# A token tower with attention and 32 experts: setup, hand-over to the experts and filler products rearranged

### Which function is being tuned?

```python
h = sum over 4 vocabulary ranges of (take(emb_i, ids) @ proj_i.T where the id is in range i)   # 256 wide
h = h + attention(layernorm(h))        # 16 heads of 16, causal, a linear bias by distance
# experts: x = layernorm(h)
probs = softmax(x @ gate_weight.T); topw, topi = top_k(probs, 8); topw /= topw.sum(-1)
pos   = running count of each expert over (token, choice)      # at most 256 rows of an expert count
buf[topi, pos] = x                                             # 32 experts x 256 rows
gate, up = split(buf @ gate_up_proj.T); eo = (silu(gate) * up) @ down_proj.T
out = h + sum over the 8 choices of topw * eo[topi, pos]
```

### Which lines change?

The identity matrix is made earlier, both embedding tiles are cleared at the start, the first two sequences gather straight from the index tile, and several clears on VectorE move behind the indices. Sequence 0 has its keys, values and queries ahead of the embedding of sequence 1. In the last steps the softmax, its copies, the residual and the counts of the last sequence go ahead of other work, the transfer of the last counts goes ahead of that of the last rows, and the weights of expert 0 are transposed and split inside the steps, in other PSUM banks. Row numbers of the experts run four ahead instead of five. The filler products are placed and counted otherwise. The core of the diff:

```diff
...
+                if i == NB + 2:
+                    return
+                if has(-3) or i == NB + 3:
+                    b, p = (i - 3, 1 - par) if i < NB + 3 else (NB - 1, par)
                     wait(sp, row_ready, b + 1)
                     sp.dma_start(xrow[bass.ds(b * S, S), :], xr[:, p, :]).then_inc(row_out[p], 16)
...
+            pool.wait_ge(pool_step, 2)
+            nc.gpsimd.affine_select(out=ident[:], in_=ident[:], compare_op=ALU.not_equal, fill=1.0, base=0,
+                                    pattern=[[-1, P]], channel_multiplier=1).then_inc(ident_ready, 1)
+            for p in range(2):
+                nc.gpsimd.memset(emb[:, p, :], 0.0).then_inc(emb_clear, 1)
...
-            pool.wait_ge(pool_step, 2)
-            nc.gpsimd.affine_select(out=ident[:], in_=ident[:], compare_op=ALU.not_equal, fill=1.0, base=0,
-                                    pattern=[[-1, P]], channel_multiplier=1)
...
+                if known(b) and b < 2:
+                    wait(pool, emb_clear, b + 1)
+                    return
                 wait(pool, embT_done, b - 1)
...
+                    place = ids_all[:, b, n:n + 1] if known(b) and b < 2 else idx[:, p, n:n + 1]
...
-                        in_offset=bass.IndirectOffsetOnAxis(ap=idx[:, p, n:n + 1], axis=0),
+                        in_offset=bass.IndirectOffsetOnAxis(ap=place, axis=0),
...
+                first = known(i) and i == -1
+                if first:
+                    normal_copy(i + 1, 1 - par)
                 if has(2):
...
+                if known(i) and i == NB - 1:
+                    exps(i, par, 3)
+                    yT_copy(i - 1, 1 - par)
+                    route_exp(i - 3, 1 - par)
+                    ln2T_copy(i - 2, par)
+                    return
...
+                    route_exp(i - 3, 1 - par)
+                if known(i) and i == NB + 1:
+                    gate_up_weights(0, 0)
...
+                if known(i) and i == NB + 1:
+                    down_weights(0, 0)
...
-            gate_up_weights(0, 0)
-            down_weights(0, 0)
             gate_up_weights(1, 1)
+            down_weights(1, 1)
             tokens(0, 0)
...
             v.tensor_copy(ids_f[:], ids_rows[:]).then_inc(ids_float, 1)
-            v.memset(zeros[:], 0.0).then_inc(zeros_ready, 1)
             v.memset(ones[:], 1.0)
             v.memset(seen[:, 1, :], 0.0)
-            v.memset(vv[:, :, :, D:D + 1], 1.0)
-            v.memset(vv[:, :, :, D + 1:2 * D], 0.0)
-            v.memset(hT_b[F1:P, :], 0.0)
-            v.memset(dnT[F1:P, :, 1, :], 0.0).then_inc(pad_ready, 1)
-            dve.wait_ge(pool_const, 1)
-            v.tensor_copy(upper[:], upper_f[:])
-            link(v.tensor_copy(rel[:], rel_i[:]))
-
             dve.wait_ge(setup_T, 1)
             link(v.tensor_copy(ids_t[:], bank[3][:, 0:NB]))
...
             v.tensor_tensor(ids_all[:].rearrange("p b n -> p n b"), low[:], shifted[:], ALU.add).then_inc(ids_ready, 1)

+            v.memset(vv[:, :, :, D:D + 1], 1.0)
+            v.memset(vv[:, :, :, D + 1:2 * D], 0.0)
...
             v.tensor_scalar(wq[:], wkqv[:, :, DM:2 * DM], QSCALE, None, ALU.mult).then_inc(setup_ready, 1)
+            v.memset(zeros[:], 0.0).then_inc(zeros_ready, 1)
+            v.memset(hT_b[F1:P, :], 0.0)
+            v.memset(dnT[F1:P, :, 1, :], 0.0).then_inc(pad_ready, 1)
...
+                first = known(i) and i == -1
+                if first:
+                    values(i + 1, other)
+                    keys(i + 1, other)
+                    queries(i + 1, other)
...
+                    for c in range(2):
+                        wait(dve, probT_done, NC * i + c + 1)
+                        wait(dve, pv_done, i)
+                        v.tensor_copy(pT[:, c, :, :], probT_ps[c][:].rearrange("p (j s) -> p j s", j=HC)
+                                      ).then_inc(probT_copied, 1)
                 if has(-3):
                     chosen(i - 3, other)
+                if known(i) and i == NB + 2:
+                    see(i - 3, other)
+                    count(i - 4, same, t(-4))
...
+                last = known(i) and i == NB
+                if last:
+                    residual(i - 1, other, t(-1))
                 if has(-2):
                     logits_copy(i - 2, same)
+                if last:
+                    stats2(i - 1, other)
...
             spread(0, 0)
+            spread(1, 1)
             number(0, 0)
-            spread(1, 1)
+            spread(2, 0)
             number(1, 1)
-            spread(2, 0)
+            spread(3, 1)
             number(2, 0)
-            spread(3, 1)
-            number(3, 1)
             weights(1, 1)
             spread(4, 0)
-            number(4, 0)
-            spread(5, 1)
             take_weights(0, 0, 0)
             tokens_rest(0, 0)
...
                 gates(e)
+                if known(e) and e == 0:
+                    number(3, 1)
...
-                if not known(e) or e + 5 < NE:
-                    number(e + 5, 1 - p)
+                if not known(e) or e + 4 < NE:
+                    number(e + 4, p)
...
-            pe.wait_ge(pool_const, 1)
+            pe.wait_ge(ident_ready, 1)
...
+                if known(i) and i == 0:
+                    wait(pe, h_copied, 2)
...
+            def gate_upT(e, p, t):
+                wait(pe, gu_in[p], 48 * (t + 1))
+                ps = guT_first if known(e) and e == 0 else guT_ps
+                if known(e) and e == 0:
+                    wait(pe, probT_copied, NC * NB)
+                    wait(pe, score_read, NC * NB)
+                elif not (known(e) and e == 1):
+                    wait(pe, guT_copied, e)
...
                 if has(0):
-                    if known(i) and i < 2:
-                        keep_busy(5 if i else 12)
                     scores(i, same)
...
+                if first:
+                    keep_busy(4)
+                    keys(i + 1, other)
+                    values(i + 1, other)
+                    queries(i + 1, other)
...
+                    if known(i) and i == -2:
+                        keep_busy(16)
+                if has(1) and not first:
                     keys(i + 1, other)
                 if has(-1):
                     ytok(i - 1)
...
+                late = known(i) and i >= NB
+                if has(-2) and not late:
                     route(i - 2, same)
                 if has(-1):
                     output(i - 1, other)
+                if has(-2) and late:
+                    route(i - 2, same)
+                if known(i) and i == NB:
+                    gate_upT(0, 0, 0)
+                    downT(0, 0, 0)

...
             pe.wait_ge(pad_ready, 1)
+            keep_busy(3)
             pe.wait_ge(cnt_copied, NB)
...
-                        wait(pe, rows_ready, min(e + 5, NE) if known(e) else e + 5)
+                        wait(pe, rows_ready, min(max(e + 4, 3) if e else 3, NE) if known(e) else e + 4)
...
-            gate_upT(0, 0, 0)
-            downT(0, 0, 0)
+            gate_upT(1, 1, 0)
+            downT(1, 1, 0)
             for n in range(2):
                 pe.wait_ge(cnt_out[n], 16 * (NB - n))
-            for e in range(4):
+            for e in range(3):
                 rows(e, e % 2)
-            gate_upT(1, 1, 0)
-            rows(4, 0)
+            keep_busy(14)
             tokensT(0, 0, 0)

             def expert(e, x, t):

                 p = x % 2
-                if not known(e) or e + 1 < NE:
+                if not known(e) or 0 < e < NE - 1:
                     downT(e + 1, 1 - p, 2 * t + (x + 1) // 2)
                 gate_up(e, p)
+                if known(e) and e == 0:
+                    rows(3, 1)
                 if not known(e) or e + 1 < NE:
                     tokensT(e + 1, (x + 1) % XB, t + (x + 1) // XB)
                 if not known(e) or e + 2 < NE:
                     gate_upT(e + 2, p, 2 * t + x // 2 + 1)
-                if not known(e) or e + 5 < NE:
-                    rows(e + 5, 1 - p)
+                if not known(e) or e + 4 < NE:
+                    rows(e + 4, p)
                 down(e, p)

             for e in range(XB):

...
```

More of the change, by code:

```diff
@@ L220, in bass_lm_tower_kernel @@
         guT_ps = bank[4:6]
+        guT_first = [bank[0], bank[3]]
         dnT_ps = bank[6]
+        dnT_first = bank[2]
         xgT_ps = bank[7]
@@ L229, in bass_lm_tower_kernel @@
         pool_const = sem("pool_const")
+        ident_ready = sem("ident_ready")
         pool_step = sem("pool_step")
@@ L450, in prepare_gather, with gather @@
                 wait(pool, emb_clear, b + 1)
-                wait(pool, idx_copied, b + 1)
-            def gather(p):
+                wait(pool, idx_copied, b - 1)
+            def gather(b, p):
                 for n in range(4):
+                    place = ids_all[:, b, n:n + 1] if known(b) and b < 2 else idx[:, p, n:n + 1]
                     nc.gpsimd.indirect_dma_start(
```

(110 more changed lines are left out.)

2 lines of the change are left out of this document (removed).

### Where does the old version spend its time?

The page is one execution under the profiler, slowest core; times in us unless marked ns, Lnnn a source line. Parts: engine busy times, 40 slices in busy tenths (PEclk is TensorE's granted clock), DMA queues, the critical chain, the costliest instruction groups (busy, mean ns, idle before and its releaser), DMA issues.

```text
span 644.0 us, 16973 instructions
## 1 busy us (share of the span) xinstructions
PE 576.1 (89%) x5132; PEld 503.0 (78%) x5132; DVE 484.4 (75%) x1686; ACT 412.3 (64%) x1187; POOL 377.2 (59%) x430
## 2 busy tenths in 40 slices
PE   5699999999999999999999986389999899898880
PEld 4688888888888888888878864279998888787770
DVE  6168899999999999999989995657767676675530
ACT  0158888888888888888878874145554555455440
POOL 5654465564656565564556211328777787778774
PEclk9799999999999999999999998569999999999996
DMA  4300000101010100101010001328878787888843
GB/s 107 109 3 10 27 21 23 35 19 36 19 36 19 36 19 19 36 19 36 18 35 21 29 28 37 102 81 178 191 178 170 169 183 164 183 170 176 175 73 43
DMA packets 54463, 48.84 MB, mean 76 GB/s; under 512 B 13848, under 2 KB 52123, under 8 KB 54429
## 3 DMA queue, kind: packets, MB, share of 16 engines
q0 software_dynamic: 16896, 18.07, 17.2%
q1 hardware_dynamic: 37532, 30.35, 16.0%
HBM read 35.60 MB, written 17.86 MB: 83 GB/s over the span
## 4 chain that ended last, share of the span: by engine, by line
POOL 22%; issue 16%; PE 9%; ACT 2%; DMA 2%; DVE 1%; POOLq 1%; DVEq 0%; ACTq 0%
POOL out_dram L515 11%; POOL xg L505 9%; DMA out_dram<-eo,rows_all 2%; PE bank L1059 1%; ACT sc L533 1%; PE bank L1085 1%; POOL emb L456 1%; PE bank L1067 1%; PE bank L1040 1%; PE bank L1128 1%; PE bank L1116 1%; PE bank L1029 1%; PE bank L1101 1%; ACT pT L540 0%; PE bank L1134 0%
## 5 line engine op out<-in xcount | busy, mean ns | idle before, releaser
L533 ACT ACTIVATE sc<-sc,mn 128x128 f32<-128x128 f32 x512 | 160.2, 394 | 1.7 <-DVE mn L712 1.7
L456 POOL DMA_INDIRECT emb<-in_L_tok_emb_dram,idx x128 | 134.4, 1050 | 39.0 <-issue 35.6
L515 POOL DMA_INDIRECT out_dram<-eo,rows_all x64 | 102.9, 1607 | 43.6 <-DMA out_dram<-eo,rows_all 17.8
L540 ACT COPY pT<-bank 128x512 f32<-128x512 f32 x128 | 74.7, 584 | 30.5 <-PE bank L1059 28.8
L706 DVE TENSOR_TENSOR sc<-bank,bias_neg 128x512 f32<-128x512 f32 x128 | 83.7, 673 | 13.0 <-PE bank L1040 11.0
L465 POOL TENSOR_TENSOR rs<-ve,minus_half 128x1 f32<-128x1 f32 x32 | 17.5, 547 | 120.9 <-DVE ve L719 120.9
L712 DVE TENSOR_REDUCE mn<-sc 128x4 f32<-128x512 f32 x128 | 83.2, 668 | 0.0
L505 POOL DMA_INDIRECT xg<-xrow,rows_all x64 | 63.5, 992 | 31.6 <-issue 18.9
L1059 PE MATMUL bank<-ident,sc 128*128 128x128 f32 x512 | 73.3, 276 | 0.6 <-ACT sc L533 0.5
L620 ACT ACTIVATE eo<-bank,wcol 128x256 f32<-128x256 f32 x64 | 26.9, 471 | 66.7 <-DMA out_dram<-eo,rows_all 53.9
L1059 PEld LDWEIGHTS bank<-ident,sc 128*128 128x128 f32 x512 | 57.3, 141 | 11.5 <-issue 10.3
(11 more groups left out here) (165 smaller groups left out, 1486.8 us busy)
## 6 DMA issues: line engine op xcount, KB each, us to landing
gu<-_L_ffn_gate_up_proj_dram SPq DMA_DIRECT2D x32, 256.0 KB
dn<-in_L_ffn_down_proj_dram SPq DMA_DIRECT2D x32, 192.0 KB, 3.7
xrow<-xr SPq DMA_DIRECT2D x32, 144.0 KB, 1.8
gu<-_L_ffn_gate_up_proj_dram SPq DMA_DIRECT2D x64, 64.0 KB
out_dram<-h SPq DMA_DIRECT2D x32, 128.0 KB, 1.8
emb<-in_L_tok_emb_dram,idx POOLq DMA_INDIRECT x128, 2.3
xg<-xrow,rows_all POOLq DMA_INDIRECT x64, 3.0
out_dram<-eo,rows_all POOLq DMA_INDIRECT x64, 4.5
```

What stands on the lines that cost most here:

```text
L456: nc.gpsimd.indirect_dma_start(out=emb[:, p, STARTS[n]:STARTS[n] + WIDTHS[n]], out_offset=None, in_=EMBS[n], in_offset=bass.IndirectOffset ...
L515: nc.gpsimd.indirect_dma_start(out=out, out_offset=bass.IndirectOffsetOnAxis(ap=rows_all[:, e, c:c + 1], axis=0), in_=eo[:, p, c, :], in_o ...
L533: last = nc.scalar.activation(sc[:, p, c, j, :], sc[:, p, c, j, :], ACT.Exp, bias=mn[:, p, c, j:j + 1], scale=-1.0)
L540: nc.scalar.copy(pT[:, c, :, :], probT_ps[c][:].rearrange("p (j s) -> p j s", j=HC)).then_inc(probT_copied, 1)
```

### How fast was the old version?

| what | value |
|---|---|
| time, median of 3 runs (range) | 643.47 us (643.04 to 646.87) |
| profiled execution: its own time, its span | 645.84 us, 644.0 us |
| busy share of TensorE, VectorE, ScalarE, GpSimd | 89%, 75%, 64%, 59% |
| granted TensorE clock, 14 to 28 us | 0.82 of full speed |
| granted TensorE clock, 58 to 372 us | 1.00 |
| granted TensorE clock, 398 to 424 us | 0.51 |
| TensorE busy, 58 to 160 us (steady steps) | 101.52 of 102 us |
| TensorE busy, 398 to 424 us | 10.34 of 26 us |
| first product of experts 1, 2, 3 | 432.09, 438.00, 443.90 us |
| TensorE busy, 540 to 644 us (experts) | 79.40 of 104 us |

### What did the forecast say?

GpSimd's add and fetch issues were taken to pace the experts at 6.6 us each, after a steady TensorE loop; 6 us from setup plus a first add 7.5 us earlier sum to 13.5, giving 630 us, between 625 and 636.

### What happened to the run time?

The kernel now needs 1.6% less time.

The changed kernel takes 632.71 us (631.36 to 633.27) against 643.25 us (639.18 to 646.87): ratio 0.9843, 95% interval 0.9807 to 0.9879, that is 8 to 12 us less. The profiled execution took 632.18 us, its span is 630.4 us (before 645.84 and 644.0).

A forecast was written before the change was run, and what follows sets the result against it.

The forecast's parts named there:

- the prediction's main step: Loop and experts: both paces unchanged, so savings before the first scores and between last sequence and first add reach the end.
- the forecast's sum: Whole kernel: 6 us from setup and a first add 7.5 us earlier, sum 13.5 us, giving 630 us.
- earlier gathers: Setup: clears and VectorE's memsets move out of the way; first gather near 5 instead of 8.33, 3.3 us earlier.
- a reciprocal root that no longer queues behind gathers: Setup: the first reciprocal root is no longer queued behind gathers, 0.7 us.
- going first saves about 4 us and gives 2 back: Setup: sequence 0's keys skip second embedding and 16 fillers, about 4 us; second hidden product before scores returns 2.
- forecast 2 us from the order: Tail: last softmax chunk ahead of other copies, two copies on VectorE, last residual first save about 2 us.
- The early split of expert 0's weights: Tail: expert 0's weights, split before the counts land, save another 1.5 us; spreading starts near 404 instead of 407.51.
- Hand-over: forecast 4: Spreading to first add: fewer row numbers, no second expert's weights before first tokens; first product near 417.5 instead of 423.96.
- The named way to lose: Loop start, hand-over, adds: half clock and later row numbers eat savings, ending at 645 us; within 1% 0.07.

The follow-up runs named there:

- the setup part of the change alone: Kernel before with early identity, cleared embedding tiles, direct gathers, sequence 0 first, new setup fillers; steps and experts as before: 639.03 us against 643.94, ratio 0.9931.
- the hand-over part alone: Kernel before with the new last steps, expert 0's weights inside them, three row numbers, 14 fillers; setup as before: 641.16 us against 643.94, ratio 0.9945.

### Why was the prediction right, and where its sum was off?

**The main cause.** The kernel is faster because its first add comes 12.7 us earlier (433.06 to 420.35 us) and the adds on GpSimd, which set the end, keep their pace of 6.6 us an expert. 7.4 us are gained before the first scores, the rest between the last scores and the first add. With the setup part of the change alone the first add came 6.7 us earlier and the kernel took 639.03 us against 643.94; with the hand-over part alone 4.2 us earlier, and 641.16 us. That what is saved ahead of two stretches of fixed pace reaches the end was the prediction's main step, and it held: first to last scores took 343.35 us before and 343.44 after. The 13.5 us of the forecast's sum are more than the medians' 10.5; that they come so near the 13.6 of the profiled pair is in part luck, since that execution of before was 2.6 us above its median.

**Setup: the size was near (6 us forecast, 7.4 found), and by luck, for half of the reasons were wrong.** The forecast added 3.3 us for earlier gathers, 0.7 for a reciprocal root that no longer queues behind gathers, and 2 net for the new order. Of the 7.4 us, 2.6 lie ahead of the first transposes of gathered rows (17.90 to 15.33), none between these and the transposes of the normalised sequence 0 (6.05 us before, 6.09 after), and 4.9 from there to the scores (11.85, now 7.00).

The gathers start 2.8 us earlier and gave more than was forecast, but not all of it to TensorE. Before, the fourth and last gather of sequence 0 was a slow one (3.70 us on GpSimd, the others 1.0 to 1.3); now the slow one falls on sequence 1, and by the completions in the trace the rows of sequence 0 have landed at 12.1 us, where TensorE's wait for them ended at 17.9 before. Yet 40 filler matmuls, which the change left where they were, hold TensorE from 9.08 to 15.49, and the transposes follow them. In the profile of the kernel with the last softmax chunk moved ahead, these 40 took 7.49 us instead of 6.41, and the transposes came at 16.41, although the gathers started at the same time. What fewer of them would give was not tried. The reciprocal root's wait did fall, from 0.64 to 0.09 us, but the 32 new fillers behind the first hidden product took 0.6 us back; leaving them out did not lower the clock in the one execution profiled.

The step "going first saves about 4 us and gives 2 back", the keys, values and queries of sequence 0 ahead of the embedding of sequence 1, failed: with sequence 0 back in its old order, and all else changed, the scores started at 28.27 us, as early as with the new order (28.42). What shortened the 11.85 us between the transposes and the scores to 6.85 there was not in the sum: 2.6 us because TensorE ran at 2.4 instead of 1.2 GHz, and 2.4 us because fillers were taken out.

**Last steps: forecast 2 us from the order, found none.** The last softmax does end 1.7 us earlier relative to the last scores (10.68 us behind them before, 8.97 after), but the product of its weights with the values came 12.7 us behind them instead of 12.2. Its last transposes wait 2.2 us in TensorE's queue behind the routing and output products of the two sequences before, whose inputs ScalarE now copies after the softmax. With these transposes issued first, that product came 11.7 us behind the scores. The residual, too, was no wait: it followed its product within 0.1 us before and after. And the normalisation behind the residual now ends a new wait of 0.95 us, for the transfer of the rows of sequence 29, which leaves later relative to the residual: 2.93 us lie between the residual and the normalised rows, 1.95 before. The early split of expert 0's weights was priced at 1.5 us; spreading follows the last count by 2.74 us instead of 3.83, so it gave 1.1. In sum spreading came 0.7 us earlier behind the last scores in this pair (28.4 to 27.6), and in the other profiled kernels with the same last steps 27.9 to 29.8 us behind them: that the last steps gained anything is not shown.

**Hand-over: forecast 4, found 4.7 (3.7 to 4.7 over the five profiled kernels that have it whole).** Three row numbers instead of five ahead of the first tokens bring the first product 12.3 us behind spreading instead of 16.5. The 28 fillers in that place were forecast to limit this and to raise the clock, and both showed: without them the product came 1.5 us earlier and the first add 2.1 to 3.1 us later, at a clock of 0.50 from 412 to 420 us instead of 1.00. Full clock took the first expert's 18 products from 4.2 to 2.4 us, but part is lost again, since TensorE then waits 1.1 us (to 415.31) for the gated values before the row numbers of expert 3, and the down product stands behind them: product to add fell by 0.6 us only.

**The named way to lose** was that fewer fillers let the clock fall at the start of the loop, that the fillers ahead of the tokens run at half clock too, and that adds wait for later row numbers. The first did not occur (the clock was 1.00 from 14 to 58 us), nor the third (6.54 us an expert). The second did for the most part: the 28 fillers took 5.27 us, with the clock at 0.50 until 408 us, and they cost the first product 1.5 us; but behind them the clock was up, which gave more back.

**What stays open.** In the last steps the clock differed between executions of kernels whose instructions there are the same (1.00, 0.97, 0.86 and 0.70 from 380 to 388 us), and spreading came 27.6 to 29.8 us behind the last scores. Differences of under 2 us between the variants are therefore not told apart by their times. The two parts alone moved the first add by 6.7 and 4.2 us, both together by 12.7; whether the 1.8 us between are more than such differences is open.

### What carries over to other kernels?

Where a loop and a tail run at fixed pace, microseconds saved ahead of them reach the end whole, so look at the start and at the hand-over first. Before moving work ahead on one engine, look at what the next engine's program order puts in front of its consumer, and at whether another input comes just as late: the new order brought the keys 1.6 us forward here (24.16 to 22.53) and the scores not at all. The same holds for transfers: the first embedding rows landed 5.8 us earlier and TensorE started on them 2.6 us earlier, because fillers stood in front. Price fillers from the trace on both sides: 28 of them paid 2 to 3 us where half clock lay ahead of a serial product, 32 others cost 0.6 us where, in the one execution profiled, the clock stayed up without them.

### What did the runs show of the hardware?

- The length of an idle time alone did not decide TensorE's clock. Ahead of the same transposes of setup, it was 1.2 GHz after 3.33 us of idle time in the kernel before (0.50 from 24 to 28 us); after 2.78 us, without the 32 fillers, it stayed at 2.4 GHz; after 2.79 us, with the hand-over part alone, it fell again (0.88 from 24 to 26 us, 0.50 from 26 to 28). The Trainium skill, page "TensorE: Matmul & The Clock Gate", section "What's actually happening", says that the throttled state is the default and activity releases it; the traces agree, with 0.50 after idle time and 1.00 behind the fillers.
- One gather of the start takes 3.4 to 4.0 us on GpSimd in every profile instead of 1.0 to 1.3. In all eight profiles it ends 1.20 to 1.22 us after VectorE's 16 operations that write the bias tile (`bias_neg`, 4.28 us): at 16.33 after 15.13 in the kernel before, at 16.36 after 15.14 in the changed one. Without the 28 fillers of the hand-over, these operations happened to run 0.7 us later (to 15.86); there the slow gather was the seventh and not, as in the changed kernel, the sixth, and it ended at 17.07. So it goes with VectorE's work and not with the gather; no run left these operations out, so the cause is not shown.
- A fetch's interval on GpSimd is not its landing. Without the 28 fillers, TensorE's first tokens start at 408.85 us, when the transfer's arrival ended their wait and GpSimd was already issuing later fetches. The Trainium skill, page "Perfetto Trace Analysis", section "DMA Instruction — SWDGE (GPSIMD)", says that the profiled end is that of descriptor generation and not of the data; the trace agrees: a fetch's interval on GpSimd is 0.99 us in the mean of the changed kernel, and 3.2 us pass from issue to landing in the median.
